# A sequence encoder with attention and eight experts: gates turned by one product and spread through DRAM, matmuls in column halves

## The chip, the cores and the metric

One Trainium2 chip, one NeuronCore of it. The time is the device time of one execution in microseconds (us). TensorE (PE) does the matmuls, VectorE (DVE), ScalarE (ACT) and GpSimd (POOL) the rest, and SyncE (SP) issues the DMAs. SBUF is the memory on chip and PSUM the one that matmuls write.

## The reference, cut to what matters

The last of three stages is changed: a mixture of experts over B x S = 64 x 200 = 12,800 tokens of 64 channels, added to its input. `h` is its input; `x` is `h` with its mean taken off, over its standard deviation.

```python
logits = xt @ Wr + br                       # 8 experts
top_p, top_idx = top_k(softmax(logits), 2)
weights = top_p / top_p.sum(-1)
xn = (xt - mean) * rsqrt(var + 1e-5)
xe = xn * ln_g[e] + ln_b[e]                 # for each expert e
hid = gelu(xe @ W1[e] + b1[e])              # 64 -> 256, exact gelu
y[e] = hid @ W2[e] + b2[e]                  # 256 -> 64
out = h + weights[0] * y[top_idx[0]] + weights[1] * y[top_idx[1]]
```

## The kernel before, in words

The kernel runs a prelude (gathering embeddings, preparing weights), two layers of filter and feed forward, the attention with the second feed forward beside it (up to about 982 us), and then the experts. `X` holds the activations with 100 positions on the partitions and (128 tiles, 64 channels) along them; a tile is half a sequence.

The experts run over 16 groups of 8 tiles (800 tokens), and within a group over 8 experts; every token goes through every expert, and a gate, zero for six of the eight, weighs what comes out. The tokens stand with channels on the partitions: four tiles (400 tokens) in partitions 0 to 63 or both copies of 64 channels in 128, so that `EH2` and `EL2` (the high and low f16 halves of a normalized f32 value, the channels twice) are [128, 2, 400].

For each group, once:
- `centre`, `squares`, `scale` (VectorE, lines 718 to 732), `square` (ScalarE, line 777) and `rstd` (GpSimd, 743 to 756) normalize the tokens. `logit_scale` (GpSimd, 758 to 771) makes the factor of the logits.
- `transpose_in` (TensorE, line 793) turns the 8 tiles into the PSUM tiles `PT[0]`, `PT[1]`. `high` (ScalarE, 782) and `low` (VectorE, 737) make `EH2` and `EL2` of them.
- `logits` (TensorE, 1508, 1509) and the three parts of `route` (VectorE, 1343 to 1373, small operations each of which waits for the one ahead; `exponent` on GpSimd, 1437, between the second and the third) make the gates: `WG`, and `WP` with the gates split into f16 high and low.
- `transpose_weights` (TensorE, 1517) turns `WP` by 8 transpositions, `weights` (ScalarE, 1475) copies the result to `WT`.

For each expert `e` (number `n` over all groups):
- `up` (TensorE, 1525, 1526): four PSUM tiles `PH[i]`, each of a high and a low matmul, 128 columns of weights, 400 tokens.
- `gelu` (ScalarE, 1483): four Gelus of 128x400.
- `down` (TensorE, 1535, 1541): with the selector `SEL` the gates of expert `e` are spread over 64 partitions for each half of the tokens into the one tile `PW`; then the second layer in f32, 64 columns, into the one tile `PY`.
- `weigh` (VectorE, 1379, 1384): copies `PW` to `WBS` and makes `YW` = (`PY` + bias) times `WBS`. `accumulate` (GpSimd, 1442, 1445) adds it to `ACC`.

At the end of a group `transpose_out` (TensorE, 1548) turns `ACC` back into `PT[0]`, `finish` (VectorE, 1394) adds `X` and writes `OUT`, and SP stores it (line 1311).

The order on each engine is written out by hand in its `main(g, b)`, expert by expert, and `pipelined` unrolls two groups in a loop. On TensorE expert `e` issues `up(n)`, then `down(n - 1)`; then in expert 0 `transpose_weights` (in the first group in expert 1), in 2 `transpose_out` of the group before, in 3 `transpose_in` and in 4 `logits` of the next group. VectorE has `squares` at 2, `scale` at 3, `low` at 4, the parts of `route` at 4, 5 and 7, and `centre` at 0. The first group's norm is made in the attention (lines 981 to 1267), by the same functions.

Where one function is used by several places, its line is that of the helper. The attention's own matmuls go through `halves` (line 1116), which cuts the stationary operand into pieces of up to 64 columns, each piece to its own partitions of the output; the pieces of one call are neighbours in the instruction stream.

## Time and profile before

| | |
|---|---|
| three runs | 1434.92 us median (1434.32 to 1435.38) |
| the profiled execution | 1435.94 us, span of its core 1434.0 us |
| mean granted clock of TensorE | 0.976 |
| instructions | 34484 |
| PE busy | 1222.7 us, 85% |
| DVE busy | 974.3 us, 68% |
| ACT busy | 889.9 us, 62% |
| POOL busy | 565.7 us, 39% |

Busy times are those of the engine's own work; weight loads (PEld) overlap with matmuls and have a row of their own. Two matmuls that run beside each other in different columns both count their full duration in a mean, and once in a busy time. The granted clock is a share of 2.4 GHz; a stretch at 0.5 runs at 1.2 GHz.

### The profile page before, as it was taken

What the parts mean: (1) busy time and instruction counts of PE and PEld (TensorE: products, weight loads), DVE (VectorE), ACT (ScalarE), POOL (GpSimd) and SP (SyncE); (2) the same over time, 40 slices, a digit from 0 to 9 for tenths busy, and PEclk for the clock granted to TensorE, in tenths of its full rate; (3) what the DMA queues carried; (4) which work ended last, traced back from release to release, by engine and by line L of the source; (5) the groups of instructions that cost most, each with busy time, mean ns of one, the idle gap of its engine ahead of it and who ended that gap; (6) DMA issues with size and microseconds to landing.
All of it is one profiled execution on the core that took longest, in us unless ns stands there. A gap on an engine that the chain in (4) does not pass through costs nothing. (4 is left out here: it accounts for less than half of the span.)

```text
span 1434.0 us, 34484 instructions
## 1 busy us (share of the span) xinstructions
PE 1222.7 (85%) x12943; PEld 817.9 (57%) x12943; DVE 974.3 (68%) x1805; ACT 889.9 (62%) x1532; POOL 565.7 (39%) x612
## 2 busy tenths in 40 slices
PE   0051779976599999999999999998999999999998
PEld 0041754464377777777777777884444444444443
DVE  2348659844566666677777776665778777778784
ACT  2010027612377777777777777785778777778775
POOL 6777018921111222222222222103555555655653
PEclk9999989988699999999999999998999999999999
DMA  4620220020000000000000000000000000000000
GB/s 56 126 64 21 68 77 1 0 86 23 1 2 2 2 0 0 0 0 0 0 0 0 0 0 0 1 2 1 7 7 9 10 6 6 11 6 6 11 6 12
DMA packets 52793, 22.60 MB, mean 16 GB/s; under 512 B 35070, under 2 KB 50852, under 8 KB 52708
## 3 DMA queue, kind: packets, MB, share of 16 engines
q1 hardware_dynamic: 49535, 18.53, 5.7%
q0 software_dynamic: 3200, 3.28, 1.2%
q8 instruction: 39, 0.64, 0.2%
q14 instruction: 19, 0.15, 0.0%
HBM read 18.37 MB, written 3.43 MB: 15 GB/s over the span
## 5 line engine op out<-in xcount | busy, mean ns | idle before, releaser
L1483 ACT ACTIVATE m_G<-m_PH,B1S,SC 128x400 f32<-128x400 f32 x512 | 309.2, 689 | 70.2 <-PE m_PH L1526 70.2
L1069 ACT ACTIVATE a_AT<-a_PS,SC 100x800 f32<-100x800 f32 x256 | 237.2, 927 | 49.5 <-PE a_PS L1116 45.1
L897 DVE TENSOR_TENSOR a_TS<-a_PTT,a_TS 64x400 f16<-64x400 f32 x256 | 146.4, 572 | 86.9 <-ACT a_TS L1048 82.9
L1116 PE MATMUL a_PS<-a_TS,a_H 128*64 128x200 f16 (+1 forms) x2048 | 200.1, 250 | 0.0
L1116 PE MATMUL a_PS<-a_TS,a_L 128*64 128x200 f16 (+1 forms) x2048 | 200.0, 250 | 0.0
L1204 PE MATMUL a_PO<-a_AT,a_U 100*64 100x200 f32 x2048 | 196.3, 333 | 0.0
L1541 PE MATMUL m_PY<-m_G,W2S 128*64 128x400 f32 x1024 | 194.7, 502 | 0.0
L1445 POOL TENSOR_TENSOR m_ACC<-m_ACC,m_YW 128x400 f32<-128x400 f32 x112 | 116.8, 1042 | 141.5 <-DVE m_YW L1384 141.5
L1525 PE MATMUL m_PH<-m_H,W1S 128*128 128x400 f16 x512 | 172.6, 337 | 0.0
L1526 PE MATMUL m_PH<-m_L,W1S 128*128 128x400 f16 x512 | 171.8, 336 | 0.0
L1048 ACT CAST a_TS<-a_PTT 64x400 f16<-64x400 f32 x256 | 123.8, 484 | 65.2 <-PE a_PTT L1116 62.1
L996 POOL TENSOR_TENSOR a_RS<-a_SS,EPS_L 100x4 f32<-100x4 f32 x32 | 6.4, 202 | 383.1 <-DVE a_SS L873 383.1
L1204 PEld LDWEIGHTS a_PO<-a_AT,a_U 100*64 100x64 f32 x2048 | 146.5, 137 | 14.2
L1116 PEld LDWEIGHTS a_PS<-a_TS,a_L 128*64 128x64 f16 (+1 forms) x2048 | 123.4, 105 | 17.4 <-issue 8.9
L889 DVE COPY a_U<-a_PU 100x512 f32<-100x512 f32 x128 | 88.3, 690 | 65.1 <-PE a_PU L1116 63.8
L1116 PEld LDWEIGHTS a_PS<-a_TS,a_H 128*64 128x64 f16 (+1 forms) x2048 | 122.9, 104 | 16.0 <-issue 7.7
L288 POOL DMA_INDIRECT Z<-in_L_tok_item_emb_dram,IDX x100 | 108.0, 1080 | 33.7 <-issue 30.2
L1384 DVE SCALAR_TENSOR_TENSOR m_YW<-m_PY,B2S,m_WBS 128x400 f32<-128x400 f32 x128 | 81.1, 634 | 54.1 <-PE m_PY L1541 48.4
L1541 PEld LDWEIGHTS m_PY<-m_G,W2S 128*64 128x64 f32 x1024 | 72.2, 138 | 54.1 <-issue 50.5
L1379 DVE COPY m_WBS<-m_PW 128x400 f32<-128x400 f32 x128 | 73.1, 571 | 30.3 <-PE m_PW L1535 25.4
L1525 PEld LDWEIGHTS m_PH<-m_H,W1S 128*128 128x128 f16 x512 | 50.5, 99 | 70.2 <-ACT m_G L1483 42.4
L630 ACT ACTIVATE f_SQ<-f_CEN 100x512 f32<-100x512 f32 x36 | 21.2, 622 | 86.1 <-DVE f_CEN L569 86.1
(229 smaller groups left out, 2313.4 us busy)
## 6 DMA issues: line engine op xcount, KB each, us to landing
T<-kernels_dram SPq DMA_DIRECT2D x32, 312.5 KB
out_dram<-m_OUT SPq DMA_DIRECT2D x16, 200.0 KB
Z<-in_L_tok_item_emb_dram,IDX POOLq DMA_INDIRECT x100, 3.2
W1N<-in_L_ffn_W_dram SPq DMA_DIRECT2D x2, 512.0 KB
POS<-in_L_tok_pos_emb_dram SPq DMA_DIRECT2D x2, 350.0 KB
W1R<-in_L_ffn_W_dram SPq DMA_DIRECT2D x1, 512.0 KB
W2S<-in_L_ffn_W_dram SPq DMA_DIRECT2D x1, 512.0 KB
D1Z<-in_L_tok_d_w_dram SPq DMA_DIRECT2D x2, 128.0 KB
```

Of the source, the lines that this page charges most:

```text
L288: nc.gpsimd.indirect_dma_start(Z[:, t, :], None, emb, bass.IndirectOffsetOnAxis(ap=IDX[:, t:t + 1], axis=0)).then_inc(sem(f"gathered{t // ...
L889: nc.vector.tensor_copy(U[b][:, i, :, :].rearrange("s h d -> s (h d)"), PU[0:S, :]).then_inc(sem("a_u_sb"), 1)
L897: nc.vector.tensor_tensor(ts[other, h % 2, :], PTT[own, 0:NC], ts[own, h % 2, :], ALU.subtract).then_inc(sem("a_tlow"), 1)
L1048: nc.scalar.copy(TS[h // 2 % 2][own, h % 2, :], PTT[own, 0:NC]).then_inc(sem("a_tcast"), 1)
L1069: nc.scalar.activation(AT[k][:], PS[k % 2][0:S, :, 0:NC], ACT.Tanh, scale=SC[0:S, 0:1]).then_inc(sem("a_tanh"), 1)
L1116: last = nc.tensor.matmul(out[lo:hi], w[:, lo:hi], x, **flags)
L1204: last = nc.tensor.matmul(PO[bb * HID:(bb + 1) * HID, 0:SEQ], U[b][:, 2 * bb + jc, h, :], AT[h % 4][:, bb, jc * SEQ:(jc + 1) * SEQ], start ...
L1445: nc.gpsimd.tensor_tensor(ACC[b][:], ACC[b][:], YW[e % 2][:], ALU.add).then_inc(sem("m_acc"), 1)
L1483: nc.scalar.activation(G[e % 2][:, k, c, :], PH[i][:, 0:NC], ACT.Gelu, bias=B1S[:, e, c:c + 1], scale=SC[:, 2:3]).then_inc(sem("m_gelu"), 1)
L1525: nc.tensor.matmul(PH[i][:, 0:NC], w, EH2[b][:, k, :], start=True, stop=False)
L1526: nc.tensor.matmul(PH[i][:, 0:NC], w, EL2[b][:, k, :], start=False, stop=True).then_inc(sem("m_h"), 1)
L1541: last = nc.tensor.matmul(PY[k * HID:(k + 1) * HID, 0:NC], W2S[:, e, c, :], G[e % 2][:, k, c, :], start=(c == 0), stop=(c == 1))
```

## The change

- `SEL`, `WP`, `EYE16`, `PW` and the `WBS` copies out of PSUM go. `route` writes `WG` as [100, (expert, tile)], and `turn_gates` turns it by one f32 product with the identity into [64, 100] (`PWT`, in `PT[1]`). `gates_out` (VectorE) copies it to `WT`, SP stores that in DRAM (`turn_dram[g]`), waits for it to land, and reads it back in 8 DMAs, each broadcast over 64 partitions for two experts, into `WBS` [128, 8, 400].
- `PY` becomes two tiles, and `down` waits for the weighing two experts back.
- The next group's norm moves: `transpose_in` to expert 0, `logits` to 1, `low` to 1, the parts of `route` to 1, 2 and 3; `centre` at 4, `square` at 5, `squares` and `rstd` at 6 and `scale` at 7 are those of the group after the next. `turn_gates` and `gates_out` of the next group are at expert 5.
- Every matmul of the stage is cut in column halves (`column_halves`). The transpositions become plain f32 products with the identity. `transpose_in` of group 0, in the attention, changes likewise.
- `logits` moves from `PT[0]` to `PT[1]`. The groups run by `in_order` in place of `pipelined`; group 1's norm is made in `begin`.
- The load of `SEL` in the prelude, a memset and a cast go.

```diff
--- before.py
+++ after.py
...
+        def column_halves(out, w, x, m, **flags):
+
+            for lo in range(0, m, HID):
+                hi = min(lo + HID, m)
+                last = nc.tensor.matmul(out[lo:hi], w[:, lo:hi], x, **flags)
+            return last
...
                 pe.wait_ge(sem("m_norm"), g + 1)
-                if not first(g):
-                    pe.wait_ge(sem("m_wt"), g)
-                if not isinstance(g, int) or g >= 2:
-                    pe.wait_ge(sem("m_out"), g - 1)
+                if not isinstance(g, int) or g >= 3:
+                    pe.wait_ge(sem("m_out"), g - 2)
                 for t in range(GT):
-                    last = nc.tensor.transpose(PT[t // 4][:, (t % 4) * S:(t % 4 + 1) * S],
-                                               EXN[b][:, t, :, :], EYE[0:S, 0:S])
+                    last = column_halves(PT[t // 4][:, (t % 4) * S:(t % 4 + 1) * S],
+                                         EXN[b][:, t, :, :].rearrange("s d h -> s (d h)"), EYE[0:S, 0:S], P,
+                                         start=True, stop=True)
...
-            WG = sb(st, "m_WG", [S, GT, EXPERTS])
-            WP = sb(st, "m_WP", [S, GT, P], F16)
-            EYE16 = sb(st, "m_EYE16", [S, S], F16)
-            WT = two("m_WT", [P, 2, NC], F16)
+            WG = sb(st, "m_WG", [S, EXPERTS * GT])
+            WT = sb(st, "m_WT", [EXPERTS * GT, S])
             G = two("m_G", [P, 2, 2, NC])
-            WBS = two("m_WBS", [P, NC])
+            WBS = sb(st, "m_WBS", [P, EXPERTS, NC])
...
-            PL = PT[0]
+            PL = PT[1]
+            PWT = PT[1][0:EXPERTS * GT, NC:NC + S]
             PH = [pb(st, f"m_PH{i}", [P, 512]) for i in range(4)]
-            PY = pb(st, "m_PY", [P, 512])
-            PW = pb(st, "m_PW", [P, 512])
-            PW16 = PT[1][:, 0:NC].bitcast(F16)
+            PY = [pb(st, f"m_PY{i}", [P, 512]) for i in range(2)]
...
+            def in_order(eng, begin, main):
+
+                begin()
+                for g in range(4):
+                    main(g, g % 2)
+                with eng.Fori(2, GROUPS // 2 - 1) as i:
+                    for b in range(2):
+                        main(2 * i + b, b)
+                for g in range(GROUPS - 2, GROUPS):
+                    main(g, g % 2)
...
+                def store(g):
                     sp.wait_ge(sem("m_out"), g + 1)
                     sp.dma_start(out_v[:, g * GT:(g + 1) * GT, :], OUT[g % 2][:]).then_inc(sem(f"m_stored{g % 2}"), 16)
...
+                def gates(g):
+                    flat = turn_dram[g].rearrange("s h -> (s h)")
+                    by_token = flat.rearrange("(n s) -> n s", s=S)
+                    by_expert = flat.rearrange("(e k c) -> e k c", e=EXPERTS, k=2)
+                    sp.wait_ge(sem("m_wt"), g + 1)
+                    sp.dma_start(by_token, WT[:]).then_inc(sem("m_gates_stored"), 16)
+                    sp.wait_ge(sem("m_gates_stored"), 16 * (g + 1))
+                    for j in range(EXPERTS // 2):
+                        pair = slice(2 * j, 2 * j + 2)
+                        if g > 0:
+                            sp.wait_ge(sem("m_yw"), EXPERTS * (g - 1) + 2 * j + 2)
+                        for k in range(2):
+                            sp.dma_start(WBS[k * HID:(k + 1) * HID, pair, :],
+                                         by_expert[pair, k, :].partition_broadcast(HID)
+                                         ).then_inc(sem(f"m_gates_loaded{j}"), 16)
+
+                for g in range(GROUPS):
+                    if g >= 2:
+                        store(g - 2)
+                    gates(g)
+                for g in range(GROUPS - 2, GROUPS):
+                    store(g)
...
-                        link(v.tensor_tensor(WG[:], OH1[:], OH2[:], ALU.add))
                         if not first(g):
                             dve.wait_ge(sem("m_wt_ps"), g)
-                        link(v.tensor_copy(WP[:, :, 0:EXPERTS], WG[:]))
-                        v.tensor_tensor(WP[:, :, HID:HID + EXPERTS], WG[:], WP[:, :, 0:EXPERTS],
-                                        ALU.subtract).then_inc(sem("m_wp"), 1)
-
-                def weigh(n, e):
-
-                    dve.wait_ge(sem("m_w"), n + 1)
-                    nc.vector.tensor_copy(WBS[e % 2][:], PW[:, 0:NC]).then_inc(sem("m_wbs"), 1)
-                    dve.wait_ge(sem("m_wbs"), n + 1)
+                        v.tensor_tensor(WG[:].rearrange("s (e t) -> s t e", t=GT), OH1[:], OH2[:],
+                                        ALU.add).then_inc(sem("m_wg"), 1)
+
+                def gates_out(g):
+                    dve.wait_ge(sem("m_wt_ps"), g + 1)
+                    if not first(g):
+                        dve.wait_ge(sem("m_gates_stored"), g * 16)
+                    nc.vector.tensor_copy(WT[:], PWT).then_inc(sem("m_wt"), 1)
+
+                def weigh(n, e, g):
+
+                    dve.wait_ge(sem(f"m_gates_loaded{e // 2}"), (g + 1) * 32)
                     dve.wait_ge(sem("m_y"), n + 1)
                     if late(n):
                         dve.wait_ge(sem("m_acc"), n - 1)
-                    nc.vector.scalar_tensor_tensor(YW[e % 2][:], PY[:, 0:NC], B2S[:, e:e + 1], WBS[e % 2][:],
+                    nc.vector.scalar_tensor_tensor(YW[e % 2][:], PY[e % 2][:, 0:NC], B2S[:, e:e + 1], WBS[:, e, :],
                                                    ALU.add, ALU.mult).then_inc(sem("m_yw"), 1)
...
+                def begin():
+                    route(0, 0, 0)
+                    route(0, 0, 1)
+                    centre(1, 1)
+                    route(0, 0, 2)
+                    squares(1, 1)
+                    scale(1, 1)
...
                         if exists(nxt):
-                            if e == 2:
-                                squares(nxt, nb)
-                            if e == 3:
-                                scale(nxt, nb)
-                            if e == 4:
+                            if e == 1:
                                 low(nxt, nb)
+                            if e == 1 and first(g):
+                                gates_out(0)
+                        if exists(g + 2):
+                            if e == 6:
+                                squares(g + 2, b)
+                            if e == 7:
+                                scale(g + 2, b)
                         if e > 0:
-                            weigh(n - 1, e - 1)
+                            weigh(n - 1, e - 1, g)
                         elif exists(g - 1):
-                            weigh(n - 1, EXPERTS - 1)
-                        if exists(nxt) and e == 0:
-                            centre(nxt, nb)
-                        if exists(nxt) and e in (4, 5, 7):
-                            route(nxt, nb, (4, 5, 7).index(e))
-                pipelined(dve, GROUPS, 2, [(begin, 0), (main, 1)])
-                weigh(GROUPS * EXPERTS - 1, EXPERTS - 1)
+                            weigh(n - 1, EXPERTS - 1, g - 1)
+                        if exists(g + 2) and e == 4:
+                            centre(g + 2, b)
+                        if exists(nxt) and e in (1, 2, 3):
+                            route(nxt, nb, e - 1)
+                        if exists(nxt) and e == 5:
+                            gates_out(nxt)
...
+                def begin():
+                    exponent(0, 0)
+                    rstd(1, 1)
...
                         if exists(nxt):
-                            if e == 2:
-                                rstd(nxt, nb)
-                            if e == 3:
+                            if e == 0:
                                 logit_scale(nxt, nb)
-                            if e == 6:
-                                exponent(nxt, nb)
+                        if exists(g + 2) and e == 6:
+                            rstd(g + 2, b)
...
+                        if exists(nxt) and e == 2:
+                            exponent(nxt, nb)
...
+                def begin():
+                    square(1, 1)
...
                         gelu(g * EXPERTS + e, e)
-                        if e == 0:
-                            weights(g, b)
-                        if exists(nxt):
-                            if e == 1:
-                                square(nxt, nb)
-                            if e == 3:
-                                high(nxt, nb)
-                pipelined(act, GROUPS, 2, [(main, 1)])
+                        if exists(g + 1) and e == 0:
+                            high(g + 1, 1 - b)
+                        if exists(g + 2) and e == 5:
+                            square(g + 2, b)
...
-                        o = PL[0:S, t * EXPERTS:(t + 1) * EXPERTS]
-                        nc.tensor.matmul(o, EH2[b][:, t // 4, cols], WRS[:], start=True, stop=False)
-                        last = nc.tensor.matmul(o, EL2[b][:, t // 4, cols], WRS[:], start=False, stop=True)
+                        o = PL[:, t * EXPERTS:(t + 1) * EXPERTS]
+                        column_halves(o, EH2[b][:, t // 4, cols], WRS[:], S, start=True, stop=False)
+                        last = column_halves(o, EL2[b][:, t // 4, cols], WRS[:], S, start=False, stop=True)
...
+                def turn_gates(g):
+                    pe.wait_ge(sem("m_wg"), g + 1)
+                    nc.tensor.matmul(PWT, WG[:], EYE[0:S, 0:S], start=True, stop=True).then_inc(sem("m_wt_ps"), 1)
...
-                    nc.tensor.matmul(PH[i][:, 0:NC], w, EH2[b][:, k, :], start=True, stop=False)
-                    nc.tensor.matmul(PH[i][:, 0:NC], w, EL2[b][:, k, :], start=False, stop=True).then_inc(sem("m_h"), 1)
-
-                def down(n, e, b, group):
-                    if not first(n):
-                        pe.wait_ge(sem("m_wbs"), n)
-                        pe.wait_ge(sem("m_yw"), n)
-                    if e == 0:
-                        pe.wait_ge(sem("m_wt"), group + 1)
-                    for k in range(2):
-                        last = nc.tensor.matmul(PW[k * HID:(k + 1) * HID, 0:NC], SEL[:, e, :], WT[b][:, k, :],
-                                                start=True, stop=True)
-                    last.then_inc(sem("m_w"), 1)
+                    column_halves(PH[i][:, 0:NC], w, EH2[b][:, k, :], P, start=True, stop=False)
+                    column_halves(PH[i][:, 0:NC], w, EL2[b][:, k, :], P, start=False, stop=True).then_inc(sem("m_h"), 1)
+
+                def down(n, e):
+                    if late(n):
+                        pe.wait_ge(sem("m_yw"), n - 1)
                     pe.wait_ge(sem("m_gelu"), 4 * n + 4)
                     for c in range(2):
                         for k in range(2):
-                            last = nc.tensor.matmul(PY[k * HID:(k + 1) * HID, 0:NC], W2S[:, e, c, :],
+                            last = nc.tensor.matmul(PY[e % 2][k * HID:(k + 1) * HID, 0:NC], W2S[:, e, c, :],
                                                     G[e % 2][:, k, c, :], start=(c == 0), stop=(c == 1))
                     last.then_inc(sem("m_y"), 1)
...
                 def transpose_out(g, b):
                     pe.wait_ge(sem("m_acc"), EXPERTS * (g + 1))
                     for p in range(GT // 2):
-                        last = nc.tensor.transpose(PT[0][0:S, p * P:(p + 1) * P], ACC[b][:, p * S:(p + 1) * S], EYE[:])
+                        last = column_halves(PT[0][:, p * P:(p + 1) * P], ACC[b][:, p * S:(p + 1) * S], EYE[:], S,
+                                             start=True, stop=True)
...
                             up(n, e, b, i)
-                        if e == 1 and first(g):
-                            transpose_weights(g, b)
                         if e > 0:
-                            down(n - 1, e - 1, b, g)
+                            down(n - 1, e - 1)
                         elif exists(g - 1):
-                            down(n - 1, EXPERTS - 1, nb, g - 1)
-                        if e == 0 and not first(g):
-                            transpose_weights(g, b)
+                            down(n - 1, EXPERTS - 1)
                         if e == 2 and exists(g - 1):
+                            if exists(nxt):
+                                pe.wait_ge(sem("m_l2"), 2 * nxt + 2)
                             transpose_out(g - 1, nb)
                         if exists(nxt):
-                            if e == 3:
+                            if e == 0:
                                 transpose_in(nxt, nb)
-                            if e == 4:
+                            if e == 1:
                                 logits(nxt, nb)
-                pipelined(pe, GROUPS, 2, [(begin, 0), (main, 1)])
-                down(GROUPS * EXPERTS - 1, EXPERTS - 1, (GROUPS - 1) % 2, GROUPS - 1)
+                            if e == 1 and first(g):
+                                turn_gates(0)
+                            if e == 5:
+                                turn_gates(nxt)
```

## Rows read from the trace of the kernel before

**Rows 1.** Busy time by stretch: us, busy us (instructions) by engine, PEclk, DMA share, GB/s
```profile
983.00:1016.84 33.84, 29.63 (x173) 13.14 (x172) 21.07 (x59) 21.39 (x36) 14.72 (x16) 0.85 0.00 0
1016.84:1399.05 382.21, 380.01 (x2523) 176.51 (x2521) 303.20 (x630) 296.86 (x504) 213.27 (x238) 1.00 0.04 8
1399.05:1434.00 34.95, 28.05 (x172) 12.21 (x170) 14.91 (x29) 20.01 (x33) 10.34 (x10) 0.96 0.06 13
```

**Rows 2.** The chain that ended last, group 15: start us, us, what
```profile
1402.31 0.53 PE m_PT L1517 x8
...
1404.19 0.29 PE m_PW L1535 x2
1404.48 1.34 PE m_PY L1541 x8
1405.83 0.28 PE m_PH L1525
1406.27 0.17 PE m_PH L1525
...
1407.29 0.29 PE m_PW L1535 x2
```

**Rows 3.** PE in time order, attention, and its weight loads by form (700 to 900 us)
```profile
752.26 0.87 PE L1116 MATMUL a_PU<-EYE,a_XN 100*64 100x100 f32 x16
752.95 0.52 PE L1116 MATMUL x_PF<-x_XT,D1Z 128*64 128x400 f32 x2
...
968.18 0.60 PE L1116 MATMUL a_PU<-EYE,a_RO 128*64 128x128 f32 x8
968.62 0.23 PE L1196 MATMUL a_PU<-a_XS,BSUM 128*64 128x1 f32 x4
968.71 0.25 PE L1116 MATMUL a_PS<-a_TS,a_H 128*64 128x200 f16 x2
...
971.21 0.34 PE L1116 MATMUL a_PTT<-a_L,AS 128*64 128x400 f16 x2
971.38 0.25 PE L1116 MATMUL a_PS<-a_TS,a_H 128*64 128x200 f16 x2
...
L1116 PEld LDWEIGHTS a_PTT<-a_L,AS 128*64 128x64 f16 x84 | 5.1, 109 | 4.6 <-issue 2.4
```

**Rows 4.** PEld by line: busy us, mean ns | idle before (1017.5 to 1402.5 us)
```profile
L1535 PEld LDWEIGHTS m_PW<-m_WT,SEL 128*64 128x64 f16 x226 | 12.4, 106 | 37.3 <-issue 37.3
```

**Rows 5.** PE in time order: first matmuls of experts 4 and 5 of a group
```profile
1194.75 0.33 PE L1525 MATMUL m_PH<-m_H,W1S 128*128 128x400 f16 x1
...
1198.60 0.33 PE L1525 MATMUL m_PH<-m_H,W1S 128*128 128x400 f16 x1
```

**Rows 6.** ACT in time order, an ordinary expert
```profile
1177.90 2.41 ACT L1483 ACTIVATE m_G<-m_PH,B1S,SC 128x400 f32<-128x400 f32 x4 [0.69 <-PE m_PH L1526]
```

**Rows 7.** DMA: a queue; an issue with KB and us to landing; SP's time issuing
```profile
q1 hardware_dynamic: 49535, 18.53, 5.7%
...
kernels_dram<-KERN SPq DMA_DIRECT2D x2, 75.0 KB, 2.1
...
53.39 0.35 SPq L260 DMA_DIRECT2D LASTW<-in_L_tok_iln_w_dram  x1
```

**Rows 8.** Group 0, DVE and POOL in time order
```profile
983.62 0.22 DVE L1343 TENSOR_TENSOR m_LOG<-m_PT,m_RV 100x64 f32<-100x64 f32 x1
...
988.95 0.17 DVE L1364 TENSOR_SCALAR m_WA<-m_EX 100x8 f32<-100x8 f32 x1 [1.82 <-POOL m_EX L1437]
...
1000.64 1.22 DVE L730 TENSOR_TENSOR m_XN<-m_CEN,m_RS 100x1024 f32<-100x1024 f32 x1
...
997.75 0.20 POOL L753 TENSOR_TENSOR m_RV<-m_SS,EPS_L 100x8 f32<-100x8 f32 x1
...
998.59 1.65 POOL L756 TENSOR_TENSOR m_RS<-m_VR,NHALF 100x8 f32<-100x8 f32 x1
```

**Rows 9.** PE in time order: the last expert's `down`
```profile
1425.74 0.36 PE L1535 MATMUL m_PW<-m_WT,SEL 128*64 128x400 f16 x2 [0.89 <-DVE m_YW L1384]
```

More of the change, by code:

```diff
@@ L124, in build @@
         BR = sb(ctx, "BR", [S, EXPERTS])
-        SEL = sb(ctx, "SEL", [P, EXPERTS, HID], F16)
         IOTA = sb(ctx, "IOTA", [S, EXPERTS])
@@ L241, in _ @@
                         (IOTA[:], iota8.partition_broadcast(S)),
-                        (SEL[:], selector),
                         (LASTW[:], iln_w[1, :].partition_broadcast(S)),
@@ L1305, in exists @@
                 return not isinstance(g, int) or 0 <= g < GROUPS
+            def in_order(eng, begin, main):
[7 more added lines that the diff above has]
+                    main(g, g % 2)
             @block.sync
             def _(sp):
-                for g in range(GROUPS):
+                def store(g):
@@ L1312, in _ @@
+                for g in range(GROUPS):
[4 more added lines that the diff above has]
+                    store(g)
                 for b in range(2):
                     sp.wait_ge(sem(f"m_stored{b}"), 16 * (GROUPS // 2))
-            NR = 20
+            NR = 18
             @block.vector
             def _(dve):
-                nc.vector.memset(WP[:], 0.0).then_inc(sem("m_init"), 1)
@@ L1397, in finish @@
                                             ALU.add).then_inc(sem("m_out"), 1)
-                def begin(g, b):
-                    if first(g):
-                        route(0, 0, 0)
-                        route(0, 0, 1)
-                        route(0, 0, 2)
+                def begin():
[5 more added lines that the diff above has]
+                    scale(1, 1)
                 def main(g, b):
@@ L1431, in _ @@
             def _(pool):
-                pool.wait_ge(sem("m_init"), 4)
+                pool.wait_ge(sem("m_init"), 2)
                 rstd, logit_scale = expert_norm_pool(pool)
@@ L1445, in accumulate @@
                         nc.gpsimd.tensor_tensor(ACC[b][:], ACC[b][:], YW[e % 2][:], ALU.add).then_inc(sem("m_acc"), 1)
-                def begin(g, b):
-                    if first(g):
-                        exponent(0, 0)
+                def begin():
+                    exponent(0, 0)
+                    rstd(1, 1)
                 def main(g, b):
@@ L1465, in main @@
                             accumulate(n - 1, EXPERTS - 1, nb)
-                pipelined(pool, GROUPS, 2, [(begin, 0), (main, 1)])
+                        if exists(nxt) and e == 2:
+                            exponent(nxt, nb)
+                in_order(pool, begin, main)
                 accumulate(GROUPS * EXPERTS - 1, EXPERTS - 1, (GROUPS - 1) % 2)
@@ L1471, in _ @@
                 square, high = expert_norm_scalar(act, PT)
-                def weights(g, b):
-                    act.wait_ge(sem("m_wt_ps"), g + 1)
-                    nc.scalar.copy(WT[b][:].rearrange("p k c -> p (k c)"), PW16).then_inc(sem("m_wt"), 1)
                 def gelu(n, e):
@@ L1547, in transpose_out, with begin @@
                     for p in range(GT // 2):
-                        last = nc.tensor.transpose(PT[0][0:S, p * P:(p + 1) * P], ACC[b][:, p * S:(p + 1) * S], EYE[:])
+                        last = column_halves(PT[0][:, p * P:(p + 1) * P], ACC[b][:, p * S:(p + 1) * S], EYE[:], S,
+                                             start=True, stop=True)
                     last.then_inc(sem("m_ot"), 1)
-                def begin(g, b):
-                    if first(g):
-                        logits(0, 0)
+                def begin():
+                    logits(0, 0)
                 def main(g, b):
```

16 lines of the change are left out of this document (6 added, 10 removed).

## The prediction

> **What bounds the kernel now.** I read the busy time by stretch first. The experts run from 983 us to the end, and their middle, fourteen whole groups of tokens, takes 1399.05 - 1016.84 = 382.2 us, 27.30 us a group, with TensorE busy for 380.0 of it at the full granted clock, ScalarE for 296.9 (21.2 a group), VectorE for 303.2 (21.7) and GpSimd for 213.3 (15.2) [rows 1]. So TensorE's own work is the length of a group, and the question is what the change does to that work; what the other engines lose or gain counts only if their work grows beyond a group or a wait reaches TensorE.
>
> The chain of waits shows one expert taken apart [rows 2]. From one m_PW to the next it is 1407.29 - 1404.19 = 3.10 us: 0.29 for the two m_PW matmuls, 1.34 for the eight m_PY instructions, 0.28 for the first m_PH matmul and 0.17 for each of the other seven (0.29 + 1.34 + 0.28 + 7 x 0.17 = 3.10). The first m_PH costs 0.11 more than the others, and it is the one at which the array goes from 64 columns to 128. The reader should see the same at the other border: two 64-column matmuls of 400 columns take 0.17 together where no 128-column one stands ahead of them (the a_PTT pair, 971.21 to 971.38) [rows 3], and m_PW takes 0.29, so 0.12 is the border (a little of it the issue). The weight loads say why: m_PW's load stood idle for 37.3 us over 226 loads, 0.33 for each expert, with nothing that it waited for but issue [rows 4]; weights of the other shape aren't loaded ahead under a running matmul. The page TensorEngine Tiling (Array Packing) of the Trainium skill, section Tiling Modes, says that changing the mode drains the engine; by that rule the trace agrees, with 0.11 us at this border.
>
> **The change part by part.**
>
> *Selector matmuls gone, all matmuls 64 columns wide.* The step removes m_PW (0.29 with its border) and the 0.11 border. `up` becomes 16 instructions in 8 pairs; the attention has this very shape, 128x400 f16 in two halves, at 0.17 a pair [rows 3], the same as one full matmul now [rows 2]. New expert: 8 x 0.17 + 1.34 = 2.70, against 3.10. Eight: 21.6 us a group.
>
> *Turning the normalized tokens in (`transpose_in`).* The attention turns 4 tiles of 100x100 by halves in 752.95 - 752.26 = 0.69 us, 16 instructions [rows 3], so 8 tiles cost 1.38. Halves are plain f32 matmuls of two instructions each, where a whole f32 transposition is one. This is a part that gets dearer. *Turning out:* two tiles by halves took 968.62 - 968.18 = 0.44 [rows 3], four take 0.88.
>
> *Logits:* 16 pairs of 8 columns. The nearest row is the attention's 64-column, one-column-wide product, two pairs in 0.09 with a switch of work in them, 0.045 a pair (968.62 to 968.71) [rows 3]; at 0.03 it would be 0.5, and above I bound it by what the step costs now, 3.85 - 3.10 = 0.75 [rows 2, 5], plus a quarter: 0.95. I take 0.045 less something for the preloading of equal shapes, 0.6; ends 0.5 and 0.95.
>
> *Gates.* One f32 product of 100 columns, two instructions, takes the place of eight transpositions. A pair of such instructions costs 0.69 / 8 = 0.09; here the two stand behind each other, so 0.2.
>
> New group: 21.6 + 1.38 + 0.88 + 0.6 + 0.2 = 24.66, against 27.30: 2.64 less, and fourteen times 37.0 us.
>
> *What must stay hidden.* ScalarE needs 21.2 a group even with the gates' copy, which goes: inside 24.66. In an ordinary expert it runs four Gelus in 2.41 us and then idles for 0.69 waiting for TensorE [rows 6]; with 2.70 an expert, 0.29 idle is left. `high` moves to the end of expert 0 and waits there for `transpose_in`, but the Gelu that it delays by some 0.5 us is needed by `down` only a whole `up` later, about 1.0 us after its end, so TensorE doesn't feel it. VectorE loses eight m_WBS copies a group and is freer than now; `scale` sits before `weigh` of expert 6 and is read at the next expert 0, 1.5 us or more later. `down` now waits for the weighing two experts back (two m_PY), not for the last one, and so stops at nothing. GpSimd gets `logit_scale`, `exponent` and `rstd` at other experts, the same work, 15.2 of 24.66; `transpose_out` at expert 2 follows the last accumulation by over 3 us. If VectorE came late by more than an expert, `down` would wait for it.
>
> *DRAM round trip on SP's queue.* Per group: a store of 25.6 KB, a wait, eight loads of 204.8 KB (64 partitions x 2 experts x 1600 B). The nearest landing is 2.1 us, for 75 KB [rows 7]. The queue moved 18.53 MB in 5.7% of 16 engines' span, 14.2 GB/s for each engine, so a load is 0.9 us of 16 engines and eight are 7.2 us of a 24.66 us group, hidden. Issuing one costs 0.35 us [rows 7]. From the copy of the turned gates to the first pair of experts at hand: 2.1 + 2 x 0.35 + 2.1 + 1.8 = 6.7 us. It begins after `weigh` in expert 5 and is needed at `weigh` in expert 1 of the next group, four experts and the turning in later, 4 x 2.70 + 1.38 = 12.2 less the copy: 5 us to spare. The later pairs wait on SP for the previous group's weighings, and nothing else is queued behind them but an output store, which has a group's time.
>
> *First group, not hidden.* Now it takes 33.84 us at a mean clock of 0.85 [rows 1]. `begin` now makes group 1's norm too, and `transpose_in` stands after the first `up`. VectorE's first gate steps begin at 983.62 and end at 988.95 - 1.82 = 987.13 [rows 8], some 0.4 earlier without the memset of m_WP; centring fits in the 1.82 us in which it waited for GpSimd's power; the rest of the gates to about 990.2; the sum of squares 0.7, GpSimd's four steps 998.59 - 997.75 + 1.65 = 2.5, `scale` 1.2 [rows 8]: 994.6. TensorE has waited since `up` of expert 0 by then, and the mean clock of 0.85 says that part of this stretch runs at 1.2 GHz even now; I take half the clock for the turning in, 2.8: 997.4. `up` of 1, `down` of 0, logits, gates, 3.5, and 0.5 of half clock: 1001.5. The round trip 6.5 to 6.7, weighing 0.6: 1008.8, and `down` of expert 2 has waited for it. Two more weighings lie between the routing steps, and then 2.7 an expert: group 1 would begin at about 1021 instead of 1016.84, 4.2 late. Group 0's turning in, at the end of the attention, by halves too: 0.4 more on the way. Together +4.6, ends 0 and +9.
>
> *Last group.* No turning of gates in it: the eight transpositions are 0.53 of the chain [rows 2]. Seven experts at 0.40, the m_ACC turn 0.4 dearer; in the tail m_PW waited 0.89 for VectorE and ran 0.17 before m_PY [rows 9]; now `down` starts when Gelu ends, 1.2 earlier, and the last turn is 0.4 dearer: -(2.8 + 0.5 - 0.4 + 1.2 - 0.4) = -3.7.
>
> The selector's load (0.35 us of SP) I cost at nothing.
>
> Sum: -37.0 + 4.6 - 3.7 = -36.1. The profiled execution took 1435.94 with a span of 1434.0; the median of the three is 1434.92, 1.0 below it. 1434.92 - 36.1 = 1398.8. A measurement of this kernel can tell about 0.2%, 2.9 us.
>
> **The rivals.**
>
> *A, ScalarE's chain takes over.* With 0.29 idle an expert, handshakes that I don't see could keep TensorE waiting. If ScalarE's present 3.10 cadence held in half of the experts, half of 8 x 0.40 is lost, 1.6 a group: 1398.8 + 15 x 1.6 = 1423. Against it: Gelus ran on without a gap wherever their input was there [rows 6].
>
> *B, slower: weight loads come to light.* The same page, section Gotcha 2: Feature Incompatibilities, says that column tiling excludes the fast weight load (and f32 transpose mode). As a mechanism here: a 128x64 f16 load takes 109 ns [rows 3], two for each pair make 0.22 us; did they run one behind another and unhidden, a pair would cost 0.22 instead of 0.17, 64 pairs a group 3.2 us: 24.66 + 3.2 = 27.9, and 15 groups give 1398.8 + 48 = 1447. It decides from 0.21 a pair (2.64 / 64 = 0.04 above 0.17). Against it stands the a_PTT pair at 0.17 with just those loads.
>
> *C, slower: the gates come late.* If the trip took 6.7 + 5 us, TensorE would wait at `down` of expert 2 in each group, and from about 6.7 + 5 + 2.6 = 14 us it would be slower than before; at 20 us 1398.8 + 15 x 8.3 = 1523. That needs loads that use a few of the 16 DMA engines only. For it: no row of this shape.
>
> *D, the borders stay.* If the 0.11 and 0.12 belong to the stages and not to the widths, 8 x 0.23 a group come back: 1398.8 + 28 = 1426. Against: f32 and f16, four names, follow each other in the attention at the plain rate [rows 3].
>
> **How the numbers follow.** Forecast 0.80, A 0.06, D 0.05, B 0.04, C 0.03, and 0.02 for a gain eaten up to nothing. The forecast's own ends: logits 15 x (-0.1 to +0.35), start -4.6 to +4.4, up to 0.2 a group of small waits, and 0.002 us either way on the 64 pairs of each group (2 in all). The best of these give 1398.8 - 1.5 - 4.6 - 2 = 1390.7, the worst 1398.8 + 5.2 + 4.4 + 3 + 2 = 1413. I take 1390 to 1411; that leaves out the far corner of the case itself and most of the rivals. Faster 0.93, same 0.01, slower 0.06.
>
> **What would show it.** No m_PW rows; m_PH rows 64 wide, 0.17 from pair to pair, the first of them included; 2.70 an expert; `transpose_in` 1.4, out 0.9; group 24.7; TensorE at the full clock and over 97% busy; VectorE not waiting for a load after group 0; a wait of 1 to 3 us in group 0. The forecast is wrong if ScalarE has no idle time left, if a pair takes over 0.18, or if VectorE waits for WBS in each group.

## The result and the profile after

The changed kernel takes 1400.62 us (median of 4, 1399.84 to 1403.17) against 1435.15 before on the same chip (1434.32 to 1437.24): a ratio of 0.9758, interval 0.9745 to 0.9772. The forecast was 1398.8, in a range of 1390 to 1411. The profiled execution took 1399.84, its span 1398.0. In seven of the thirteen traces of this case, all with a mean granted clock of 0.94 to 0.95, the first `up` starts at 980.3 to 981.8 us, and in the six with 0.97 to 0.98 at 982.1 to 983.6, whichever kernel it is, so some 2 us between the times of two kernels can come from there.

The page's busy time of each engine, and its DMA issues with KB each and us to landing:

```profile
PE 1180.3 (84%) x14447; PEld 933.7 (67%) x14447; DVE 903.6 (65%) x1659; ACT 880.6 (63%) x1516; POOL 551.8 (39%) x612
...
m_WBS<-turn_dram SPq DMA_DIRECT2D x128, 200.0 KB, 3.9
...
turn_dram<-m_WT SPq DMA_DIRECT2D x16, 25.0 KB, 1.8
```

Busy time by stretch, with the columns of [rows 1]. The first window is group 0, the second nearly the fourteen steady groups, the last three cut group 0 up:

```profile
980.46:1023.57 43.11, 27.88 (x266) 16.66 (x261) 21.61 (x60) 20.62 (x36) 16.76 (x20) 0.80 0.18 44
1023.57:1366.00 342.43, 342.43 (x3836) 282.19 (x3833) 239.35 (x501) 287.50 (x489) 197.91 (x235) 1.00 0.31 77
...
980.46:991.97 11.51, 2.02 (x31) 1.32 (x24) 7.49 (x26) 2.93 (x5) 5.11 (x6) 0.55 0.00 0
991.97:998.58 6.61, 6.61 (x52) 4.72 (x54) 1.06 (x2) 3.35 (x6) 2.04 (x4) 0.50 0.01 2
998.58:1023.57 24.99, 19.25 (x186) 10.61 (x184) 13.06 (x32) 14.34 (x25) 9.61 (x11) 1.00 0.31 76
```

In the steady stretch TensorE has no idle time left at all: 342.43 us busy of 342.43, at the full clock. What was gained against [rows 1] is TensorE's own work. The chain of waits (start, us, what) shows it piece by piece, here from groups 13 and 14:

```profile
1320.36 1.45 PE m_PT L787 x30
...
1344.87 1.45 PE m_PT L787 x30
...
1348.99 0.53 PE m_PT L787 x29
...
1349.58 1.38 PE m_PH L787 x15
1350.96 1.34 PE m_PY L1567 x8
...
1353.17 1.35 PE m_PH L787 x16
...
1355.87 1.35 PE m_PH L787 x16
...
1361.35 0.09 PE m_PT L1551
```

`up` is now 16 matmuls in 1.35 us, `down` stays at 1.34, and an expert takes 1355.87 - 1353.17 = 2.70; before it was 3.10 [rows 2]. From 1350.96 to 1353.17 stand `down` and the turning out, 2.21 - 1.34 = 0.87. The logits begin at 1348.99 and the next `down` at 1350.96; `up` takes 1.35 of these 1.97, so the logits cost 0.62 (0.53 is the piece with 29 of their records, and the others stand beside `up`). The turned gates are the piece of 0.09. The turning in starts at 1320.36 and at 1344.87: 24.51 us a group, the length of the steady groups.

So the span's change adds up, with each group counted from its first `up`. Group 0 starts 983.14 - 980.46 = 2.68 earlier and is 43.11 long instead of 1016.84 - 983.14 = 33.70 (+9.41); the fourteen groups from 1023.57 to 1366.43 take 342.86 instead of 382.21 [rows 1], -39.35; the last group, from 1366.43 to the end, takes 31.60 instead of 34.95 [rows 1], -3.35. Sum -2.68 + 9.41 - 39.35 - 3.35 = -35.97; the spans differ by 36.0.

The other engines, the steady round trip (VectorE's copy, SP's store and loads) and the tail, in time order:

```profile
1043.38 0.24 DVE L1411 COPY m_WT<-m_PT 64x100 f32<-64x100 f32 x1
1043.65 0.48 SPq L1330 DMA_DIRECT2D turn_dram<-m_WT  x1
1045.44 7.49 SPq L1337 DMA_DIRECT2D m_WBS<-turn_dram  x8
...
1387.03 2.41 ACT L1521 ACTIVATE m_G<-m_PH,B1S,SC 128x400 f32<-128x400 f32 x4 [0.28 <-PE m_PH L787]
1389.59 1.56 PE L1567 MATMUL m_PY<-m_G,W2S 128*64 128x400 f32 x8 [0.31 <-ACT m_G L1521]
```

ScalarE idles 0.28 an expert (0.29 was forecast), and the last `down` waits for Gelu and no longer for VectorE [rows 9].

Group 0, in time order on TensorE, then VectorE, SP's queue and ScalarE:

```profile
991.97 2.94 PE L787 MATMUL m_PT<-EYE,m_XN 100*64 100x100 f32 x32 [9.49 <-DVE m_XN L728]
999.81 0.36 PE L1551 MATMUL m_PT<-EYE,m_WG 100*64 100x100 f32 x2
1007.41 1.56 PE L1567 MATMUL m_PY<-m_G,W2S 128*64 128x400 f32 x8 [3.17 <-DVE m_YW L1419]
...
1016.74 0.30 PE L1551 MATMUL m_PT<-EYE,m_WG 100*64 100x100 f32 x1 [1.87 <-DVE m_WG L1404]
...
1020.14 0.36 PE L787 MATMUL m_PH<-m_H,W1S 128*64 128x400 f16 x2 [0.31 <-ACT m_G L1521]
...
1022.23 1.51 PE L1567 MATMUL m_PY<-m_G,W2S 128*64 128x400 f32 x8
```

```profile
1000.22 0.25 DVE L1411 COPY m_WT<-m_PT 64x100 f32<-64x100 f32 x1 [3.68 <-PE m_PT L1551]
1006.72 0.63 DVE L1419 SCALAR_TENSOR_TENSOR m_YW<-m_PY,B2S,m_WBS 128x400 f32<-128x400 f32 x1 [6.25 <-DMA m_WBS<-turn_dram]
...
1000.50 0.47 SPq L1330 DMA_DIRECT2D turn_dram<-m_WT  x1
1002.27 5.18 SPq L1337 DMA_DIRECT2D m_WBS<-turn_dram  x8
...
1018.88 0.63 ACT L775 ACTIVATE m_SQ<-m_CEN 100x512 f32<-100x512 f32 x1 [3.92 <-DVE m_CEN L719]
```

The reader is to see three waits of TensorE: 9.49 us for the scaled tokens, 3.17 for the first weighing, which itself waited for its loads, and 1.87 for group 1's gates. ScalarE has one too: 3.92 for VectorE's centring of group 2, whose `square` stands ahead of the Gelus of expert 6.

### The profile page after: what moved, and what is told of

Read it like the earlier page. It is cut to its first block and busy times, and to the rows that moved or that the text cites. A ratio compares the mean times of both kernels' runs of the same rounds, so it can differ in the third digit from the quotient of the medians.

```text
span 1398.0 us, 37231 instructions
## 1 busy us (share of the span) xinstructions
PE 1180.3 (84%) x14447; PEld 933.7 (67%) x14447; DVE 903.6 (65%) x1659; ACT 880.6 (63%) x1516; POOL 551.8 (39%) x612
## 5 line engine op out<-in xcount | busy, mean ns | idle before, releaser
L1567 PE MATMUL m_PY<-m_G,W2S 128*64 128x400 f32 x1024 | 211.0, 501 | 3.7 <-DVE m_YW L1419 3.4
L787 PE MATMUL m_PH<-m_H,W1S 128*64 128x400 f16 x1024 | 191.6, 335 | 0.5 <-ACT m_G L1521 0.3
L787 PE MATMUL m_PH<-m_L,W1S 128*64 128x400 f16 x1024 | 191.3, 334 | 0.0
L1567 PEld LDWEIGHTS m_PY<-m_G,W2S 128*64 128x64 f32 x1024 | 106.9, 137 | 38.1 <-issue 4.4
L787 PEld LDWEIGHTS m_PH<-m_H,W1S 128*64 128x64 f16 x1024 | 97.8, 110 | 15.1 <-ACT m_G L1521 2.3
L787 PEld LDWEIGHTS m_PH<-m_L,W1S 128*64 128x64 f16 x1024 | 98.8, 111 | 10.5 <-issue 5.1
```

Of the source, the lines that this page charges most:

```text
L787: last = nc.tensor.matmul(out[lo:hi], w[:, lo:hi], x, **flags)
L1567: last = nc.tensor.matmul(PY[e % 2][k * HID:(k + 1) * HID, 0:NC], W2S[:, e, c, :], G[e % 2][:, k, c, :], start=(c == 0), stop=(c == 1))
```

## The experiments

Lines of "before" and "after" say which kernel an edit starts from. Each time is a median, with its ratio to the kernel before on the same chip and the interval.

**Whole `up` in the changed kernel.** One part undone, for the borders (rival D).

```
-  column_halves(PH[i][:, 0:NC], w, EH2[b][:, k, :], P, start=True, stop=False)
+  nc.tensor.matmul(PH[i][:, 0:NC], w, EH2[b][:, k, :], start=True, stop=False)
...
```

> The changed kernel with `up` whole again, 128 columns. Theory: 16 borders a group come back at 0.115, 1.84 us a group, 29 us in all: 1430 us, 0.996 of the kernel before. Rival D: no change against the changed kernel, 1400.6. Should ScalarE be what bounds the changed kernel, part of the 29 would be hidden.

1431.87, 0.9975 (0.9963 to 0.9988). A group is 26.52, 2.01 more, for 16 borders: 0.126 each. One line of its chain of waits:

```profile
1076.13 0.27 PE m_PH L1558
1076.40 0.17 PE m_PH L1559
```

The first `up` matmul is back at 0.27. Almost the whole gain, 31 of 34.5 us, hangs on having one width.

**`up` in halves in the kernel before.** The same part alone.

> The kernel before with the matmuls of `up` alone in column halves. Theory (a change of width costs 0.11 to 0.12 us at each border, and a pair of halves costs as much as one whole matmul): of 16 borders in a group 8 remain, round the four steps that stay 128 or 100 columns wide, so 8 x 0.115 = 0.92 us a group, 15 us in all: 1420 us, ratio 0.990. Rival D (the gaps belong to the stages, not to the widths): no change, 1435. Rival B (halves pay for their weight loads, 0.22 a pair): 8 x 8 x 0.05 x 16 = 51 us more, less 15.

1430.91, 0.9963 (0.9949 to 0.9977): 4.2 us less, where 15 had been expected. The waits between 1016.84 and 1390 (engine, line, waited for: us in total, times, longest), and four rows of TensorE:

```profile
PEld m_PT L1524 <- DVE m_WP L1380: 14.3, 14, 1.0
...
1191.88 0.91 PE L800 MATMUL m_PT<-EYE,m_XN 100*128 100x100 f32 x8 [0.31 <-DVE m_XN L730]
...
1200.79 0.34 PE L1542 MATMUL m_PW<-m_WT,SEL 128*64 128x400 f16 x2
1203.86 0.36 PE L1542 MATMUL m_PW<-m_WT,SEL 128*64 128x400 f16 x2
...
1208.79 0.53 PE L1524 MATMUL m_PT<-m_EYE,m_WP 100*128 100x100 f16 x8 [0.34 <-DVE m_WP L1380]
```

A plain expert does take 2.87 (3.10 - 0.23), but a group is 27.0 and not 26.4. TensorE now waits at both of its turns for VectorE, and an expert beside VectorE's routing takes 1203.86 - 1200.79 = 3.07. My reading was: VectorE's chain took the gain. That was argued; the next two runs test it.

**The same without VectorE's copies of the gates**, and **without them alone**. From before; `up` in halves in the first of the two. In both the weighing multiplies by a constant, so that the output lacks the routing:

```
-  dve.wait_ge(sem("m_w"), n + 1)
-  nc.vector.tensor_copy(WBS[e % 2][:], PW[:, 0:NC]).then_inc(sem("m_wbs"), 1)
-  dve.wait_ge(sem("m_wbs"), n + 1)
...
-  ... B2S[:, e:e + 1], WBS[e % 2][:],
+  ... B2S[:, e:e + 1], B1S[:, 0, 0:1].broadcast_to([P, NC]),
...
-  pe.wait_ge(sem("m_wbs"), n)
```

> The kernel before with the up matmuls in halves, as in e1_up_halves, and VectorE's copies of the spread gates (0.57 us each, eight a group) left out: the weighing multiplies by a constant column instead of the gates, so that the routing has no effect on the output; the selector matmuls still run. If VectorE's chain is what gave the gain of the halves back in e1_up_halves, its 4.6 us of copies a group go, every expert takes the 2.87 us that the plain ones took there, a group 27.30 - 8 x 0.23 = 25.46, and the time is 1435.1 - 15 x 1.84 = 1407.5, between 1405 and 1412. If something else did (ScalarE's chain, or the selector matmuls' wait for the last weighing), the time stays at about 1431, as in e1_up_halves.

> The kernel before with VectorE's copies of the spread gates left out alone, up still in whole matmuls (the weighing multiplies by a constant column, so that the routing has no effect on the output). If TensorE's own work sets the group of the kernel before, VectorE's relief buys nothing there: 1433.5 to 1435.5. If the copies already cost TensorE time before the change, up to the 11 + 10 us that its loads waited for VectorE: down to 1425.

The copies gone alone give 1433.41, 0.9988 (0.9979 to 0.9998), a group of 27.18; with halves 1422.47, 0.9912 (0.9895 to 0.9928), a group of 26.60. So the halves are worth 10.9 us (0.58 a group) once VectorE is relieved and 4.2 (0.27 a group) when it isn't: that VectorE takes the difference is shown, as is that its copies cost next to nothing while the experts were longer. But the forecast of 1407.5 missed by 15. It let all sixteen borders of a group go, where the expectation of `up` in halves in the kernel before had counted eight that stay, and its trace says which is right (TensorE in time order, one group of the kernel with halves and no copies; each row begins an expert's selector matmuls or a step wider than 64 columns):

```profile
1182.30 0.34 PE L1538 MATMUL m_PW<-m_WT,SEL 128*64 128x400 f16 x2
...
1183.91 0.64 PE L1551 MATMUL m_PT<-EYE,m_ACC 128*100 128x128 f32 x4
...
1185.86 0.34 PE L1538 MATMUL m_PW<-m_WT,SEL 128*64 128x400 f16 x2
...
1189.84 0.34 PE L1538 MATMUL m_PW<-m_WT,SEL 128*64 128x400 f16 x2
...
1196.53 0.34 PE L1538 MATMUL m_PW<-m_WT,SEL 128*64 128x400 f16 x2
...
1199.39 0.34 PE L1538 MATMUL m_PW<-m_WT,SEL 128*64 128x400 f16 x2
...
1204.23 0.53 PE L1521 MATMUL m_PT<-m_EYE,m_WP 100*128 100x100 f16 x8 [0.30 <-DVE m_WP L1380]
```

A plain expert is 1199.39 - 1196.53 = 2.86, but the one with the turning out is 1185.86 - 1182.30 = 3.56, and it took 3.57 with whole `up` too. Four steps of each group (out, in, logits, gates) are wider than 64 columns. With `up` whole they stood beside it inside the same pair of borders; with `up` in halves each brings a pair of its own. So halving `up` alone frees only four experts of eight, 4 x 0.23 = 0.92 a group or 13.8 us. Of the 0.92 a group shows 27.18 - 26.60 = 0.58. The expert with the gates' turn is 0.24 longer than with whole `up`, as TensorE waits there for VectorE (0.30, the last row); the one with the turning in takes 1189.84 - 1185.86 = 3.98 where it took 3.82, and its rows show no wait for this 0.16. All eight pairs go only when every matmul of the stage has the one width.

**Whole turns in the changed kernel.** From after, the turning in and out by true transpositions again:

```
-  last = column_halves(PT[0][:, p * P:(p + 1) * P], ACC[b][:, p * S:(p + 1) * S], EYE[:], S,
-                       start=True, stop=True)
+  last = nc.tensor.transpose(PT[0][0:S, p * P:(p + 1) * P], ACC[b][:, p * S:(p + 1) * S], EYE[:])
...
```

> The changed kernel with true f32 transpositions (whole, one instruction each) in `transpose_in` and `transpose_out`. Theory: `transpose_in` 1.38 -> 0.75 + two borders 0.23, `transpose_out` 0.88 -> 0.48 + 0.23, 0.57 less a group, 9 us in all: 1391.8 us, 0.970 of the kernel before. If a plain product by halves is no dearer than a transposition, the borders make it 7 us slower, 1408.

1390.20, 0.9686 (0.967 to 0.9702); a group of 23.90. The two turns by halves are dearer, borders counted, by 0.61 a group (0.57 in the terms of the prediction); the change pays about 10 us for them.

**One accumulator for `down`.** From after; the forecast's "stops at nothing":

```
-  PY = [pb(st, f"m_PY{i}", [P, 512]) for i in range(2)]
+  PY = [pb(st, "m_PY", [P, 512])] * 2
...
-  if late(n):
-      pe.wait_ge(sem("m_yw"), n - 1)
+  if not first(n):
+      pe.wait_ge(sem("m_yw"), n)
```

> The changed kernel with one m_PY tile and `down` waiting for the last weighing, as before. Theory (two tiles keep VectorE's other work off TensorE): in a steady group the weighing of expert 6 ends 0.5 us after `down` of 7 would begin, since the 2.05 us `scale` stands ahead of it, and that of expert 3 0.2 us after `down` of 4: 0.7 to 1.2 us a group, 11 to 18 us in all, 1412 to 1419 us. Rival (the prediction's words, `down` stops at nothing either way): 1401.

1410.22, 0.983 (0.9814 to 0.9846): 9.6 us dearer, a little less than the 11 to 18 expected; a group of 25.10. Four of its rows:

```profile
1073.81 1.68 PE L1567 MATMUL m_PY<-m_G,W2S 128*64 128x400 f32 x8
1076.92 1.56 PE L1567 MATMUL m_PY<-m_G,W2S 128*64 128x400 f32 x8
...
1090.45 1.57 PE L1567 MATMUL m_PY<-m_G,W2S 128*64 128x400 f32 x8
...
1093.35 1.56 PE L1567 MATMUL m_PY<-m_G,W2S 128*64 128x400 f32 x8
```

From `down` of expert 6 to that of 7 it is 1076.92 - 1073.81 = 3.11 instead of 2.70, as VectorE makes `scale` ahead of the weighing, and from 3 to 4, where a routing step stands ahead of it, 2.90: 0.6 a group. The second tile hides them: 9.6 of the 34.5 us gained hang on it.

**Every load twice.** From after: ahead of a group's eight loads the same eight go into a spare tile, in all groups but the first.

```
...
+  for j in range(EXPERTS // 2 if g else 0):
+      for k in range(2):
+          sp.dma_start(SPARE[k * HID:(k + 1) * HID, 2 * j:2 * j + 2, :],
+                       by_expert[2 * j:2 * j + 2, k, :].partition_broadcast(HID)
+                       ).then_inc(sem("m_spare"), 16)
...
```

> The changed kernel with the eight loads of the gates of each group but the first issued a second time into a spare tile, ahead of the real ones. Theory (round trip hidden with about 5 us to spare, 270 GB/s while it lasts): DMA share from 0.31 to 0.6, the first real pair 5 to 7 us later and just in time, 0 to 0.5 us a group: 1400.6 to 1408. Rival C (VectorE waits for the gates, or the traffic slows the engines): 5 us a group or more, 1475.

1431.32, 0.9978 (0.9968 to 0.9988): 31 us dearer, far outside what was expected. VectorE's waits, the busy time and the loads' us to landing from 1050 to 1370, then SP's queue:

```profile
DVE m_YW L1428 <- DMA m_WBS<-turn_dram: 43.9, 12, 4.1
...
1050.00:1370.00 320.00, 307.10 (x3298) 210.06 (x3300) 206.42 (x433) 247.50 (x423) 172.62 (x206) 1.00 0.56 132
...
m_WBS<-turn_dram SPq DMA_DIRECT2D x96, 200.0 KB, 5.9
...
1101.70 5.12 SPq L1337 DMA_DIRECT2D m_SPARE<-turn_dram  x8
1106.87 5.35 SPq L1345 DMA_DIRECT2D m_WBS<-turn_dram  x8
```

The mistake was in the expectation: it had the first pair 5 to 7 us later and still just in time, with 5 to spare. The pair is issued 1106.87 - 1101.70 = 5.2 later, behind 1.6 MB of other loads, and the median from issue to landing is 5.9 where it was 3.9, so the trip is 7.2 longer. Each group takes 26.5 on average, 2.0 more, which leaves 5.2 that were to spare. The trace of the changed kernel agrees: by its landing times the first pair is at hand 4.9 to 5.5 us ahead of its weighing in groups 2 to 14. VectorE's weighing takes 0.63 in both kernels, so the traffic doesn't slow it; a trip longer by more than the 5 us to spare reaches TensorE, as rival C had it.

**The selector's load kept.** From after, with the load into a tile that nothing reads.

> The changed kernel with the selector still loaded in the prelude and used by nothing. The trace of the changed kernel reaches the experts 2.7 us earlier than that of before, which the prediction had costed at nothing. If the load that is gone gave it: 1403 us, and the experts begin at 983 us in the trace again. If the prelude's length varies from one execution or program to another for other reasons: within 0.5 us of the changed kernel beside which it is compared, 1400 to 1401, and the begin of the experts says nothing.

1399.87, 0.9762 (0.9746 to 0.9778): it costs nothing that shows. The experts are the same code as in the changed kernel, and yet group 0 takes 41.47, from 981.31 to 1022.78, instead of 43.11. The turning in begins at 992.83 at a granted clock of 0.50, as there, but 3.07 us later the clock is back:

```profile
995.90:1006.00 10.10, 7.53 (x98) 5.24 (x94) 1.37 (x4) 7.94 (x14) 0.00 (x0) 0.99 0.29 74
```

In the changed kernel's trace it took 6.61. So 1.6 us of group 0 can differ from one execution to the next, with the clock.

**Group 0's gates first.** From after: in the first group TensorE turns the gates, and VectorE copies them out, ahead of group 1's squares and turning in.

```
   route(0, 0, 2)
+  gates_out(0)
   squares(1, 1)
...
+  if e == 0 and first(g):
+      turn_gates(0)
   if e == 0:
       transpose_in(nxt, nb)
```

> The changed kernel with the gates of group 0 turned and sent to DRAM before group 1's norm and turning in, not behind them. Theory (the first group is longer because the round trip begins at 1000.2 us and TensorE waits for the first weighing at 1007.4): the trip ends before `down` of expert 0 does, the waits of 3.2 and 0.2 us before `down` and of 1.9 us before the next gates go: 5.5 to 6.5 less, 1394.6 us. Rival (the first group is long because group 1's norm stands in front of it): 0 to 1 us.

1395.99, 0.9728 (0.9711 to 0.9744), 4.6 less, where 5.5 to 6.5 was expected. In the trace group 0 is 6.5 shorter, 36.61 instead of 43.11; but its experts start at 982.88 and not at 980.46, and the code ahead of them is the same. No weighing waits for a load, and steady groups keep their 24.51: the trip's exposed part belongs to group 0 alone.

**Both, and then the norm of group 1 made beside the routing.** The first joins whole turns and early gates. The second goes on from there:

```
+  centre(1, 1)
   route(0, 0, 0)
+  squares(1, 1)
   route(0, 0, 1)
-  centre(1, 1)
+  scale(1, 1)
   route(0, 0, 2)
   gates_out(0)
-  squares(1, 1)
-  scale(1, 1)
...
-  exponent(0, 0)
   rstd(1, 1)
+  exponent(0, 0)
...
       turn_gates(0)
+      pe.wait_ge(sem("m_wt"), 1)
```

> The changed kernel with whole transpositions and with the gates of group 0 sent early, the two together. Theory (one acts on each steady group, the other on the first only): the sum, 1400.6 - 10.4 - 4.6 = 1385.6 us, 0.9655 of the kernel before. Rival (a shorter group has no room left on ScalarE or VectorE): less than the sum, 1388 to 1390.

> e8_both with the steps ahead of group 0 in another order: VectorE makes the centring, squares and scaling of group 1 between the parts of group 0's routing instead of behind them, GpSimd makes the reciprocal root before the power, and the tensor engine waits for the gates' copy before it turns group 1 in. In e8_both VectorE idles 2.59 us for the reciprocal root and 0.50 and 0.69 for other steps; with the root made beside the routing, the scaled tokens are ready about 990.5 instead of 994.5, the gates' copy about 991.5 instead of 990.1, and the turning in starts at 992 at the latest: 2 to 3.5 us less than e8_both, 1382 to 1384. If the later gates now make the first weighing wait for its loads, the gain is 0 to 1.5 us only, 1384 to 1386.

1385.63, 0.9661 (0.9644 to 0.9677), which is the sum of the two differences, 10.4 + 4.6 = 15.0. That it comes out to the tenth is chance, as the starts differ: from the first `up` to the end the traces take 417.6 in the changed kernel, 406.3 with whole turns, 411.1 with early gates and 401.6 with both, so gains of 11.2 and 6.5 give 16.0. The 1.7 that is missing is as much as group 0 differs between two executions. Then 1383.45, 0.9641 (0.9625 to 0.9657), 2.2 less still and the best kernel here. Rows of the last one's group 0:

```profile
990.22 0.59 PE L1549 MATMUL m_PT<-EYE,m_WG 100*64 100x100 f32 x2 [8.17 <-DVE m_WG L1403]
991.16 1.59 PE L796 MATMUL m_PT<-EYE,m_XN 100*128 100x100 f32 x8 [0.35 <-DVE m_WT L1410]
...
997.89 0.63 DVE L1418 SCALAR_TENSOR_TENSOR m_YW<-m_PY,B2S,m_WBS 128x400 f32<-128x400 f32 x1 [3.53 <-DMA m_WBS<-turn_dram]
```

The turning in starts at 991.2, but now the first weighing waits for its loads again: the trip is next in line. TensorE's longest wait is the 8.17 for the routing itself.

## Why the prediction was right, and where a step was off

- **The bound and the borders.** Forecast: TensorE's own work is the group, and a border costs 0.11 to 0.12. Measured: 2.01 / 16 = 0.126 a border, and an expert at 2.70; rival D, that the gaps belong to the stages, is out. What the prediction didn't say is that the eight pairs of borders go only together. The page TensorEngine Tiling (Array Packing) of the Trainium skill, section Tiling Modes, has the engine drain at a change of mode; by that rule the trace agrees in all kernels, each step of another width costing a pair of borders wherever it stands, some 0.25 us a pair.
- **The group.** 24.66 forecast, 24.51 measured. The turning out (0.88, measured 0.87) and the logits (0.6, measured 0.62) were right. The gates were the oversized term: 0.2, where their piece is 0.09. For the turning in 24.51 - 8 x 2.70 - 0.87 - 0.62 - 0.09 = 1.33 is left, where 1.38 was forecast.
- **ScalarE and VectorE (rival A).** 0.28 idle an expert and no wait of TensorE: hidden as forecast. But "`down` stops at nothing" holds only by the second tile, 9.6 us, and VectorE's relief, which the prediction only called "freer than now", is a condition of the gain: with the copies in place halves in `up` gave 4.2 us, without them 10.9.
- **Weight loads (rival B).** A pair of halves takes 0.17 in the whole stage; PEld is busy 282 of 342 us and still hidden.
- **The round trip (rival C).** 6.7 forecast, 1006.72 - 1000.22 = 6.5 measured, out of parts that were each off: issuing a load takes 5.18 / 8 = 0.65, not 0.35, the landing of a load 3.9 as a median, the store 1.8 where 2.1 stood. About 5 us to spare, as the landing times and the doubled loads show.
- **Group 0, the step that missed.** Forecast 983.14 to 1021, 37.9 us; measured 43.1. Counted from the stage's start, the walk held far: the scaled tokens at 11.46 (11.5 forecast), turned in at 14.45 (14.3), gates turned at 19.35 (18.4 forecast: half clock went on to 998.58), `down` of expert 2, behind the loads, at 26.95 (25.7). After that I had TensorE at 2.7 an expert, 12.2 us, and it took 16.2. VectorE, itself late by the loads, has all three routing steps of group 1 to make between weighings; TensorE waits 1.87 for those gates and 0.31 for a Gelu, and the last `up`, from 1020.14 to the `down` at 1022.23, takes 2.1 instead of 1.35 at ScalarE's pace. ScalarE is late because its `square` of group 2 waited 3.92 for VectorE's centring, so that the Gelus of expert 6 began at 1019.42 only. From the `down` at 1013.30, which takes 1.34, to the gates' turn at 1016.74 it is 3.4, 2.1 too many; from there to 1023.57 another 1.3 are lost, and 0.4 at the `down` of expert 3. I had counted one wait and forgotten who stands behind the waiting engine. Size of the miss: 5.2 us, of which 1.6 can be the clock's, by the run with the selector's load.
- **What covered it.** The span's change came out within 0.2 of the forecast, and that is luck: two other terms were off the other way. The stage started 2.68 us earlier, where 0.4 later was forecast, and the fourteen groups gave 39.35, not 37.0. The start isn't the selector's load, and little of it is the change's. Kernels with the same code ahead of the experts start them at 980.46, 980.84 and 981.44 with a mean clock of 0.94 to 0.95 and at 982.70 and 982.88 with 0.97; those with the code of before start them at 981.81 with 0.95 and at 982.36, 983.14 and 983.58 with 0.98. The profiled execution of the changed kernel has 0.944, that of the kernel before 0.976, and of the changed kernel's four times the one at 0.972 is 1403.17 us. What decides between the two starts stays open.

The forecast of the last group, -3.7, was measured as -3.35.

## What to carry to other kernels

Where the tensor engine is the bound, look for the steps whose width differs from their neighbours': each costs a pair of borders (0.23 to 0.25 us here), and converting one of two neighbours only moves them. Before a shorter step is credited, ask of each engine behind it whether it can follow at the new pace, and in a pipeline's first turn walk on past the first wait to the engine that was held up by it. The best version here splits the matmuls, keeps the two transpositions whole, which is 10 us of its gain over the changed kernel, and sends the gates of group 0 ahead of group 1's norm: 1383.45 against 1400.62.

## What was not expected of the hardware

- After 9.49 us without work the stretch from 991.97 to 998.58 runs at a granted clock of 0.50, the 1.2 GHz level, with TensorE busy throughout; the turning in takes 2.94 there and 1.45 later. From 998.58 it is 1.00. The clock had fallen before that pause: it is 1.00 from 980.46 to 981.50 and 0.51 from 981.50 to 982.48, with TensorE busy in both.
- A broadcast load of 200 KB from DRAM holds SP's queue for 0.65 us and lands after 3.9, though the DMA engines' share with a group's eight is only 0.31; with twice as many the share is 0.56 and VectorE waits.
- `up` in halves needs no more time than whole matmuls, though the weight loads double: 1.35 for 16, 1.36 for 8 with no border.
